# Attention in loops of four heads, projection inputs loaded earlier, and first experts in 71 tiles of 128 slots

**Trace summary.** How to read it: one execution, slowest core, us unless ns; L and a number is a source line. 1 busy time by engine, 2 the same in 40 slices (tenths; PEclk the granted TensorE clock), 3 DMA queues, 4 the chain that set the end, 5 groups by cost and what they waited for, 6 DMA issues and landing times. The chain is left out here.

```text
span 1993.7 us, 35097 instructions
## 1 busy us (share of the span) xinstructions
PE 1743.1 (87%) x11010; PEld 1102.2 (55%) x11011; DVE 1142.1 (57%) x2425; ACT 865.2 (43%) x1274; POOL 415.0 (21%) x573
## 2 busy tenths in 40 slices
PE   7999999999999999997479999999999579944772
PEld 4523443434333333336368888888888546943551
DVE  4688897979897989846821111111111287888224
ACT  3437666666676767661113232323232144130223
POOL 2310010101010000012023333333333100000782
PEclk9979999999999999998789999999999879977786
DMA  5501121212121212227723434344444300024544
GB/s 198 182 26 48 55 60 52 61 51 61 50 61 51 59 53 58 58 62 215 272 67 98 120 97 117 97 118 102 115 103 113 95 7 1 1 80 152 87 56 169
DMA packets 114083, 175.67 MB, mean 88 GB/s; under 512 B 22608, under 2 KB 87440, under 8 KB 108592
## 3 DMA queue, kind: packets, MB, share of 16 engines
q1 hardware_dynamic: 83584, 137.60, 21.8%
q0 software_dynamic: 21696, 23.85, 7.5%
q10 hardware_dynamic: 8688, 12.58, 1.8%
HBM read 130.88 MB, written 57.02 MB: 94 GB/s over the span
## 5 line engine op out<-in xcount | busy, mean ns | idle before, releaser
L594 DVE TENSOR_REDUCE unit_max<-ps_ring 128x1 f32<-128x512 f32 x1024 | 641.3, 684 | 103.4 <-PE ps_ring L486 96.9
L580 ACT ACTIVATE w<-ps_scores 128x1024 f32<-128x1024 f32 x512 | 498.3, 1022 | 259.6 <-PE ps_scores L549 259.2
L486 PE MATMUL ps_ring<-k_stack,q_stack 96*128 96x512 bf16 x1024 | 364.8, 398 | 24.3 <-issue 14.0
L549 PE MATMUL ps_scores<-q_stack,k_stack 98*128 98x512 bf16 x1024 | 312.1, 387 | 2.6 <-ACT w L580 2.5
L1496 PE MATMUL m_ps_h<-m_xt,w1s 128*128 128x256 f32 x1248 | 277.9, 381 | 0.8 <-DVE m_xt L1547 0.8
L1508 PE MATMUL m_ps_y<-w,m_ht 128*128 x1248 | 275.8, 379 | 0.0
L508 PE MATMUL ps_o<-w,v_padded 128*32 128x256 f32 x4096 | 264.9, 388 | 0.0
L1496 PEld LDWEIGHTS m_ps_h<-m_xt,w1s 128*128 128x128 f32 x1248 | 238.5, 191 | 33.9 <-DVE m_xt L1547 1.2
L1508 PEld LDWEIGHTS m_ps_y<-w,m_ht 128*128 128x128 f32 x1248 | 234.2, 190 | 30.3
L486 PEld LDWEIGHTS ps_ring<-k_stack,q_stack 96*128 96x128 bf16 x1024 | 99.3, 97 | 271.1 <-DVE unit_max L594 175.6
L1528 ACT ACTIVATE m_ht<-m_ps_h,w1s 128x256 f32<-128x256 f32 x312 | 131.0, 471 | 139.5 <-PE m_ps_h L1496 139.5
(11 more groups left out here) (259 smaller groups left out, 1545.4 us busy)
## 6 DMA issues: line engine op xcount, KB each, us to landing
w1s<-in_w SPq DMA_DIRECT2D x39, 1028.0 KB
o_raw<-o_transposed SPq DMA_DIRECT2D x64, 128.0 KB
rows<-g_rows SPq DMA_DIRECT2D x16, 512.0 KB, 2.9
y<-sums SPq DMA_DIRECT2D x16, 512.0 KB, 7.4
q_parts<-qk_part SPq DMA_DIRECT2D x16, 384.0 KB, 2.7
k_parts<-qk_part SPq DMA_DIRECT2D x16, 384.0 KB, 2.8
q_stack<-q_parts SPq DMA_DIRECT2D x64, 96.0 KB
k_stack<-k_parts SPq DMA_DIRECT2D x64, 96.0 KB
```

Source lines behind the costliest of these rows:

```text
L486: nc.tensor.matmul(out[:, :], qs[0:STACK, u, qt * P:(qt + 1) * P], ks[0:STACK, u, half * HALF:(half + 1) * HALF], start=True, stop=True).t ...
L549: mm = nc.tensor.matmul(p_s[kt % 2][:, half * HALF:(half + 1) * HALF], ks[:, u % SLOTS, kt * P:(kt + 1) * P], qs[:, u % SLOTS, half * HALF ...
L580: nc.scalar.activation(pt[:, kt, :], p_s[kt % 2][:, :], ACT.Exp, scale=SCALE)\
L594: nc.vector.tensor_reduce(unit_max[:, u % 2, half, qt:qt + 1], src[:, :], axis=AX.X, op=ALU.max).then_inc(ring_used, count)
```

**Timings so far.**

| | before |
|---|---|
| median of 3 runs | 1998.94 us (1989.66 to 1999.36) |
| profiled execution, its own time | 1995.94 us |
| its span | 1993.7 us |
| mean granted TensorE clock | 0.932 |
| TensorE busy (PE) | 1743.1 us, 87% |
| VectorE busy (DVE) | 1142.1 us, 57% |
| ScalarE busy (ACT) | 865.2 us, 43% |
| GpSimd busy (POOL) | 415.0 us, 21% |
| W1 loads of the first experts | 39 of 1028.0 KB |

**Task.**

```python
def _L0_attn_ref(x, Wq, bq, Wk, bk, Wv, bv, Wo, bo):      # x: (4, 1024, 256), 16 heads of 16
    Q, K, V = (proj(Wq, bq), proj(Wk, bk), proj(Wv, bv))
    scores = jnp.einsum('bhqd,bhkd->bhqk', Q, K) * scale
    attn = jax.nn.softmax(scores, axis=-1)
    out = jnp.einsum('bhqk,bhkd->bhqd', attn, V)
    out = out.transpose(0, 2, 1, 3).reshape(B, S, D)
    return out @ Wo.T + bo

def _L0_ffn_ref(x, w_gate, W1, b1, W2, b2):               # 8 experts, hidden 1024
    flat_x = x.reshape(-1, D)
    gate = jax.nn.softmax(flat_x @ w_gate.T, axis=-1)
    topk_scores, topk_idx = jax.lax.top_k(gate, TOP_K)     # TOP_K = 2
    cw = (jax.nn.one_hot(topk_idx, N_EXPERTS, dtype=flat_x.dtype) * topk_scores[..., None]).sum(axis=1)
    h = jax.nn.gelu(jnp.einsum('td,edh->teh', flat_x, W1) + b1, approximate=False)
    y = jnp.einsum('teh,ehd->ted', h, W2) + b2
    return jnp.einsum('ted,te->td', y, cw).reshape(B, S, D)

x = L0_attn_x
x = _layernorm(x + _L0_attn_ref(x, ...), axis=-1)
x = _layernorm(x + _L0_ffn_ref(x, ...), axis=-1)
x = _layernorm(x + _L1_attn_ref(x, ...), axis=-1)          # wavelets with linear attention
x = _layernorm(x + _L1_ffn_ref(x, ...), axis=-1)           # 8 experts of capacity 640, hidden 256
```

**Patch.** Attention's loop bodies of TensorE, ScalarE and GpSimd now hold four heads (SLOTS) instead of eight (HEADS), so their loops run 14 bodies between the two written-out ends instead of six; SyncE and VectorE keep bodies of eight. All eight blocks of tokens for the projection have buffers of their own, are loaded during the last eight heads, and get their bias from GpSimd at the end of attention; the output stage waits for the last denominators at its third pair of tiles instead of ahead of the first, scales the last block at the ninth instead of the sixth, and issues its W2 loads after the reciprocals. The first experts run as 71 tiles of 128 slots, with half the gather, scatter and activation of a unit each, 1 MB of W1 each, and all PSUM tiles double.

```diff
-            peeled_ends(eng, GROUPS, body)
...
+        PER_GROUP = SLOTS * (2 * KT + 1) + SPARES
...
+        def groups(eng, width, body):
+            peeled_ends(eng, NH // width, body)
...
-                        if last and u == HEADS - 3:
+                                rows((u + 1) % SLOTS, count_before(HEADS, g, last, u) + j)
+                        if last and u in (0, 2, 3, 4):
+                            b = (0, 2, 3, 4).index(u)
+                            for h in range(2):
+                                sp.dma_start(xin[2 * b + h][:, :, :], c.tokens[b, h, :, :, :]).then_inc(c.x_loaded[2 * b + h], 16)
+                        if last and u == 1:
                             sp.dma_start(wo[:, :, :], a.wo.rearrange("(c p) n -> p c n", p=P)).then_inc(c.wo_loaded, 16)
                             sp.dma_start(bo[:, :], a.bo.partition_broadcast(P)).then_inc(c.bo_loaded, 16)
-                            for h in range(2):
-                                sp.dma_start(xin[h][:, :, :], c.tokens[0, h, :, :, :]).then_inc(c.x_loaded[h], 16)
-                groups(sp, body)
+                groups(sp, HEADS, body)
...
+                for h in range(2 * B):
...
-                    for u in range(HEADS):
-                        n = g * HEADS + u
+                    for u in range(SLOTS):
+                        n = g * SLOTS + u
...
-                groups(pe, body)
-                pv(NH - 1, HEADS - 1, BURSTS - 1)
+                groups(pe, SLOTS, body)
+                pv(NH - 1, SLOTS - 1, BURSTS - 1)
...
-                groups(dve, body)
+                groups(dve, HEADS, body)
...
                 sp.wait_ge(c.scaled, BLOCKS)
                 load_block(sp, c, BLOCKS)
-                for b in range(1, 2):
-                    for h in range(2):
-                        sp.dma_start(xin[2 * b + h][:, :, :], c.tokens[b, h, :, :, :]).then_inc(c.x_loaded[2 * b + h], 16)
                 sp.wait_ge(c.inverted, BLOCKS)
                 store_reciprocals(sp, c, BLOCKS)
-                sp.dma_start(w2[:, 0:FC, :], w2_experts[0]).then_inc(w2_loaded, 16)
                 sp.wait_ge(c.inv_stored, LAST)
                 load_reciprocals(sp, c, BLOCKS)
-                for b in range(2, B):
-                    for h in range(2):
-                        sp.wait_ge(summed, (b - 2) * PAIRS + 2 * h + 2)
-                        sp.dma_start(xin[2 * (b % 2) + h][:, :, :], c.tokens[b, h, :, :, :])\
-                            .then_inc(c.x_loaded[2 * (b % 2) + h], 16)
-                    sp.dma_start(w2[:, (b - 1) * FC:b * FC, :], w2_experts[b - 1]).then_inc(w2_loaded, 16)
-                sp.dma_start(w2[:, (B - 1) * FC:B * FC, :], w2_experts[B - 1]).then_inc(w2_loaded, 16)
-            @block.gpsimd
-            def _(pool):
-                for b in range(1, B):
-                    for h in range(2):
-                        x = 2 * (b % 2) + h
-                        pool.wait_ge(c.x_loaded[x], b // 2 * 16 + 16)
-                        nc.gpsimd.tensor_tensor(xin[x][:, :, :], xin[x][:, :, :],
-                                                bcast(bo[:, :].unsqueeze(1), [P, HB, D]), ALU.add)\
-                            .then_inc(c.bias_added, 1)
+                for e in range(E // 2):
+                    sp.dma_start(w2[:, e * FC:(e + 1) * FC, :], w2_experts[e]).then_inc(w2_loaded, 16)
...
-                dve.wait_ge(c.den_loaded, LAST)
-                nc.vector.reciprocal(c.rden[:, :], c.den[:, :]).then_inc(c.inverted, 1)
                 for i in range(NT // 2):
                     b, s = i // PAIRS, i % PAIRS
-                    if i == 5:
+                    if i == 2:
+                        dve.wait_ge(c.den_loaded, LAST)
+                        nc.vector.reciprocal(c.rden[:, :], c.den[:, :]).then_inc(c.inverted, 1)
+                    if i == 8:
...
-def stage_experts_wide(nc, c, tiles, F, w1, w2, b2, func, rows, sums):
-    FC, T = F // P, 2 * P
-    BANKS = FC // 2
+def stage_experts_tiles(nc, c, tiles, F, w1, w2, b2, func, rows, sums):
+    FC = F // P
+    PER_BANK = HALF // P
+    BANKS = FC // PER_BANK
...
-        ht = [mem.sb(f"m_ht{u}", [P, FC, T]) for u in range(2)]
...
-        p_x = mem.ps("m_ps_x")
-        p_h = [mem.ps(f"m_ps_h{n}") for n in range(BANKS)]
-        p_y = [mem.ps(f"m_ps_y{j}") for j in range(2)]
+        xg = [mem.sb(f"m_x{u}", [P, D]) for u in range(2)]
+        xt = [mem.sb(f"m_xt{u}", [P, KC, P]) for u in range(2)]
+        ht = [mem.sb(f"m_ht{u}", [P, FC, P]) for u in range(2)]
+        ys = [mem.sb(f"m_y{u}", [P, D]) for u in range(2)]
+        p_x = [mem.ps(f"m_ps_x{u}") for u in range(2)]
+        p_h = [[mem.ps(f"m_ps_h{u}{n}") for n in range(BANKS)] for u in range(2)]
+        p_y = [mem.ps(f"m_ps_y{u}") for u in range(2)]
...
-            tile(0, 0, 0, False)
-            with eng.Fori(0, (tiles - 3) // 2) as g:
-                for u in (1, 0):
-                    tile(g * 2 + 2 - u, u, g + 1 - u, False)
-            tile(tiles - 2, 1, (tiles - 3) // 2, False)
-            tile(tiles - 1, 0, (tiles - 1) // 2, True)
+            tile(0, 0, 0)
+            tile(1, 1, 0)
+            with eng.Fori(0, PAIRS) as g:
+                for u in range(2):
+                    tile(g * 2 + 2 + u, u, g + 1)
+            for t in range(tiles - 3, tiles):
+                tile(t, t % 2, t // 2)
...
         with nc.Block() as block:
             @block.sync
             def _(sp):
                 owner = sp.alloc_register(Mem.label("owner_sp"))
-                def tile(t, u):
+                def tile(t, u, n):
+                    if isinstance(t, int) and t < 2:
+                        return
                     wait_apart(sp, spare_sp, act_done, t * FC - FC)
                     load_first_weights(sp, c, owner, w1, t, u)
-                with sp.Fori(0, (tiles - 3) // 2) as g:
-                    for u in range(2):
-                        tile(g * 2 + 2 + u, u)
-                tile(tiles - 1, 0)
+                sequence(sp, tile)
             @block.gpsimd
             def _(pool):
                 def gather(t, u):
-                    for j in range(2):
-                        wait_apart(pool, spare_p, idx_g, t * 2 + j + 1)
-                        pool.indirect_dma_start(out=xg[u][:, j, :], out_offset=None, in_=rows,
-                                                in_offset=bass.IndirectOffsetOnAxis(ap=ig[u][j][:, :], axis=0))\
-                            .then_inc(gathered[u], 16)
+                    wait_apart(pool, spare_p, idx_g, t + 1)
+                    pool.indirect_dma_start(out=xg[u][:, :], out_offset=None, in_=rows,
+                                            in_offset=bass.IndirectOffsetOnAxis(ap=ig[u][:, :], axis=0))\
+                        .then_inc(gathered[u], 16)
                 def add(t, u, n):
-                    wait_apart(pool, spare_p, added[1 - u], n * 32 + u * 32)
-                    for j in range(2):
-                        wait_apart(pool, spare_p, idx_s, t * 2 + j + 1)
-                        wait_apart(pool, spare_p, y_scaled, t * 2 + j + 1)
-                        pool.indirect_dma_start(out=sums, out_offset=bass.IndirectOffsetOnAxis(ap=isc[u][j][:, :], axis=0),
-                                                in_=ys[u][:, j, :], in_offset=None, bounds_check=N - 1,
-                                                oob_is_err=False, compute_op=ALU.add).then_inc(added[u], 16)
-                def tile(t, u, n, last):
-                    if not (isinstance(t, int) and t >= tiles - 2):
+                    wait_apart(pool, spare_p, added[1 - u], n * 16 + u * 16)
+                    wait_apart(pool, spare_p, idx_s, t + 1)
+                    wait_apart(pool, spare_p, y_scaled, t + 1)
+                    pool.indirect_dma_start(out=sums, out_offset=bass.IndirectOffsetOnAxis(ap=isc[u][:, :], axis=0),
+                                            in_=ys[u][:, :], in_offset=None, bounds_check=N - 1,
+                                            oob_is_err=False, compute_op=ALU.add).then_inc(added[u], 16)
+                def tile(t, u, n):
+                    if not ends(t, 2):
                         gather(t + 2, u)
                     add(t, u, n)
                 gather(0, 0)
                 gather(1, 1)
                 sequence(pool, tile)
...
             @block.tensor
             def _(pe):
                 owner = pe.alloc_register(Mem.label("owner_pe"))
                 def turn_x(t, u, n):
-                    pe.wait_ge(gathered[u], n * 32 + 32)
-                    wait_from(pe, x_copied, t)
+                    pe.wait_ge(gathered[u], n * 16 + 16)
+                    wait_from(pe, x_copied, t - 1)
                     for k in range(KC):
-                        for j in range(2):
-                            at = k * T + j * P
-                            mm = nc.tensor.transpose(p_x[:, at:at + P], xg[u][:, j, k * P:(k + 1) * P], c.ident[:, :])
```

(154 more changed lines are left out.)

29 lines of the change are left out of this document (14 added, 15 removed).

**Predicted.** TensorE was taken to bound the first experts and nearly all of attention. Experts -45, attention +22, output stage -5 and routing -2 sum to -30 us, so 1969 us, range 1938 to 1992 us.

**Effect.** New time over old: 0.9673, so faster.

| | before | after |
|---|---|---|
| median | 1999.15 us (1989.66 to 2001.94) | 1931.49 us (1930.26 to 1935.09) |
| profiled execution, its own time | 1995.94 us | 1931.91 us |
| its span | 1993.7 us | 1930.0 us |
| TensorE busy | 1743.1 us | 1696.9 us |
| W1 loads of the first experts | 39 | 71 |

The ratio of after to before is 0.9673, with a 95% interval of 0.9638 to 0.9707.

What follows compares the result with a forecast made beforehand.

Steps and rivals of the forecast that it cites:

- Attention's loops: Attention on TensorE: a four-head body, still too long to be kept, adds eight stops of 2.8 us, 22 us more.
- The case in which the code is kept: Attention on TensorE: if the body of four heads is kept, 14 us less; no chance of its own given.
- The price of a jump: Attention on TensorE: each jump back of the loop costs a stop of about 2.8 us that nothing hides.
- First experts: First experts: 71 tiles of about 7.2 us take 512 us instead of 557, 45 us less.
- The way to the other side: First experts: doubled W1 loads delay gathers; 1 us waiting per tile adds 71 us, giving 2040 us; chance of slower 0.08.
- Output stage: Output stage: two pairs before the first wait and six before the second shorten VectorE's idle time, 5 us less.
- Routing: Routing before the experts: writes 142 columns instead of 156, 2 us less.

**Why the prediction missed, point by point.**

The kernel went from 1999 to 1931 us, where 1969 us was forecast in a range of 1938 to 1992: right in direction, with a gain forecast that was too small by more than half, and outside the range. Between the two traces the first experts give 30 us, attention 27, the output stage 8 and routing 3. The experts' gain comes from 896 empty slots left out, attention's from a TensorE loop that is no longer fetched again at every jump back.

**Attention's loops: the step that failed.** The prediction saw TensorE stop for 2.8 us at each of five jumps back, took a body of four heads to be still too long to be kept, and so added eight more stops, 22 us. In the event the stops vanished. The main cause of the unforecast gain is that TensorE's body of four heads is kept once it is loaded, while the body of eight was fetched anew in every pass. The instruction queue moved 9 packets, 0.15 MB, in 100 us of attention before and none after (62 packets against 9 in 730 us). With TensorE's body alone set back to eight heads, the kernel took 1954.9 us against 1931.5, and the five stops and 61 instruction packets came back. The case in which the code is kept was named in the prediction, at 14 us less, and set aside without evidence; even so it was priced at half of the 27 us that it gave. The packets held evidence: half of the 0.15 MB of a pass is about 0.07 MB, and whether that fits was the question to ask.

The Trainium skill bears on this point: its page "Runtime: NRT & Kernel Launch", section "Instruction fetch mechanics", gives TensorE 128 KiB of instruction memory, refilled in blocks of 16 KiB. The traces agree: packets of about 16 KB, a stop at each jump back in a pass of 0.15 MB, which is more than 128 KiB, and none with half of that. The same section says that a taken branch whose target isn't in the current window of two pages forces a fetch before execution goes on. For the body of eight that is what the trace shows; the body of four, about 0.07 MB, is also longer than two blocks and yet had no stop at its thirteen jumps, so for TensorE's loop here the measurement decides against the window of two.

**The price of a jump: mis-sized.** The prediction priced it at the wait alone, 2.8 us. While TensorE stood still the granted clock fell to 1.2 GHz and stayed there for some 6 us after work had begun again: around the first jump the 7 us from 311 to 318 show a clock of 0.51. Five jumps cost 27 us of attention, 5.4 us each, where the waits add up to 14.0 us; the other 13 us, 2.6 a jump, are put down to the lower clock, for which an estimate from the windows gives at most 2.9 a jump. By the medians of the kernel with eight heads set back it is 4.7 us a jump. A kernel with TensorE's body at sixteen heads has one jump; it took 1934.7 us, 20 us less than with eight heads, and ended attention 5.7 us later than the body of four. Its code streams almost as much as that of eight heads (0.87 MB against 1.00), so the cost goes by jumps and not by bytes.

**First experts: right mechanism, gain too large.** The prediction gave 39 units 557 us, which they took, and 71 tiles 512 us, 45 us less. They took 527 us, 30 us less. Its price of the matmuls was right: its terms as printed add up to 7.26 us a tile and were written as 7.2, and the shortest tiles take 7.24 us, with 0.112 us for a record of 128 columns and 0.216 for one of 256. At 7.24 us, 71 tiles would take 514 us. What the sum left out is the wait for the gathered rows. The first tile took 10.1 us, at a granted clock of 0.71, which is 3 us more. The others took 7.40 us on average, which is 11 us more over all, and some 9 of these lie in the 30 or so tiles in which the weight load that turns the gathered rows started late. That the rows' landing sets this is read from the traces; no run issued the gathers earlier. Halving the columns does halve a record, with the doubled weight loads all but hidden, as the prediction said, but 256 slots cost 14.8 us in tiles against 14.3 in a unit (14.5 at the shortest tile). The whole gain is the 896 slots left out of 9984. With 79 tiles, nearly the old number of slots, the experts took 586 us, more than the 557 of before, and with the tiles alone put into the kernel before it took 1967.7 us against 1997.7.

**The way to the other side: came in small.** The prediction feared that doubled W1 loads would delay the gathered rows by 1 us in each tile. From issue to landing a gather took 5.4 us in the middle (5.2 to 6.6 between 1100 and 1400 us), and the rows were turned about 5.6 us after the issue, where a unit of before had left 10.5 us. The waits listed for TensorE between 1000 and 1500 us add up to only 1.7 us, but the tiles stretched by 0.16 us on average. Whether the doubled W1 loads have a part in it is open: for before no landing time is shown. The W1 loads themselves took 5.0 us of a tile's 7.4 and stayed hidden, as forecast.

**Output stage: mechanism right, size off.** With 5 us forecast, it took 8 us less. VectorE did two pairs before its wait for the denominators, and the reciprocals' round trip shrank from 12.6 to 10.4 us. With the tiles alone in the kernel before, the stage took 47.0 us, as before; with TensorE's body set back to eight heads and the new loads kept, 38.9 us; so the gain goes with the new loads and the new order. What made the trip itself shorter wasn't tried by itself; the W2 load of 1 MB, formerly issued ahead of the reload, now stands behind it.

**Routing** took 3 us less, forecast 2. The stages behind the experts took 4 us more, with nothing changed in them. In the five traces with the tiles they took 421.9 to 425.2 us, in the one trace with units 419.5; why is open.

**What to carry to other kernels.**

A wait on "issue" at the top of a TensorE loop, with instruction packets in the same stretch, meant here that the body was too long to be kept; add up the packets of one pass, and ask whether half a body would fit before pricing more jumps. Either shorten the body until the packets vanish, or make it so long that few jumps are left. Price a stop of TensorE with the time at the lower clock behind it. Judge a smaller tile by the padding that it saves against what each slot then costs, and compare the time that its gathered rows have to land with the time they need: a shortfall of a tenth of a microsecond in each tile shows in the sum though hardly any wait is listed.

**What the runs showed of the hardware.**

TensorE's loop body of four heads was kept and that of eight was not, by instruction packets: 0 against 9 in 100 us. In the kernel before, stops of 2.4 to 3.1 us were each followed by about 6 us of work at 1.2 GHz, for 5.4 us a jump in all; in the other kernels the stretch at 1.2 GHz behind a stop was 3 to 7 us. Instruction fetch without jumps showed no stop: the body of sixteen heads streamed 0.87 MB during attention, and with its one jump took 6.0 us more than the body that is kept, hardly more than the jump itself. A record of 128 columns with a 128x128 float32 weight load of its own ran every 0.112 us, one of 256 columns every 0.216 us, and every 0.222 us in tiles whose gathered rows came late. A gather of 128 rows of 1 KB took 5.2 to 6.6 us from issue to landing beside the W1 loads of 1 MB.
